# A two-block graph network on one core: edge lists on 128 partitions, ranks and scatters issued earlier, attention loops written out

## What was changed

Lists 0 and 1 lie on 128 partitions of 830 columns and a remainder of 10 edges, padded to 832 columns. One stage (`sorts`) does all three sorts, the layer norm statistics and the scatters of list 0, which read chunks of 16 columns from a ring of four. Ranks of list 0 come in two parts, 208 columns first. Scatters of lists 1 and 2 take positions and payload directly from the resident tiles and wait only for the scatters 32 ahead of them, without loops, without copies by SyncE and without the small GpSimd instruction that held each batch. Their shares by stage are new. `pipeline`, which all three attentions use, writes its groups out instead of looping.

```diff
-EP, ET = 125, 850
+EM = E0 // P
+EL = E0 - EM * P
+ET = 832
+AC = 16
+AR = 4
+EARLY = 208
+AHEAD = 16
...
-    def sort(self, which, scatter=None):
+    def sorts(self):
...
+            @block.gpsimd
+            def _(pool):
+                for n in range(2):
+                    pool.memset(key[:, n, EM:ET], 8191).then_inc(s_pad, 1)
+                last = pool.to_reg(NG0 * GE - 1)
+                pool.wait_ge(s_zero, 16)
+                for c in range(NC):
+                    j = c % AR
+                    pool.wait_ge(ld[j], 16 * (c // AR + 1) + (16 if c == NC - 1 else 0))
+                    pool.wait_ge(s_lo, c + 1)
+                    if c == 0:
+                        pool.wait_ge(s_pos0, 1)
+                    if c == EARLY // AC:
+                        pool.wait_ge(s_pos0, 2)
+                    for k in range(AC):
+                        t = c * AC + k
+                        pool.indirect_dma_start(
+                            out=self.attr_sorted, out_offset=bass.IndirectOffsetOnAxis(ap=pos0[:, t:t + 1], axis=0),
+                            in_=rows[:, j, k, :], in_offset=None,
+                            bounds_check=last, oob_is_err=False).then_inc(done[j], 16)
...
+                spread(0, i["src"])
+                sp.wait_ge(s_pad, 2)
+                rest(0, i["src"])
+                sp.dma_start(*self.repeated(self.attr_sorted, self.zattr[:, :])).then_inc(s_zero, 16)
+                for c in range(AR):
+                    chunk(c)
...
+                filled = self.fill(sp)
+                for c in range(AR, NC):
+                    chunk(c)
...
+                def ranks(lo, hi_, keep):
+
+                    mm, hh, rk = mask[:, lo:hi_], hi[:, lo:hi_], rank[:, lo:hi_]
+                    start = c.n
+                    with dve.Fori(0, NB // STEP) as t:
+                        for u in range(STEP):
+                            b = t * STEP + u
+                            c.n = start + 4 * b
+                            c(v.tensor_scalar(mm, hh, self.iota[:, bass.ds(b, 1)], None, ALU.is_equal))
+                            c(v.tensor_tensor_scan(rk, mm, zero[:, lo:hi_], base[:, bass.ds(b, 1)], ALU.add, ALU.add))
+
+                            if keep:
+                                v.tensor_scalar(base[:, bass.ds(b, 1)], rank[:, hi_ - 1:hi_], 0.0, None, ALU.add)\
+                                    .then_inc(s_c, 1)
+                            else:
+                                v.tensor_scalar(tiny[:, :], self.rowid[:, :], 0.0, None, ALU.add).then_inc(s_c, 1)
+                            c.n = c.n + 1
+                            c(v.copy_predicated(posf[:, lo:hi_], mm.bitcast(U16), rk))
...
+                    if g == 0:
+                        for n, (a, z) in enumerate(((0, EARLY), (EARLY, ET))):
+                            ranks(a, z, n == 0)
+                            v.tensor_scalar(pos0[:, a:z], posf[:, a:z], -1.0, None, ALU.add).then_inc(s_pos0, 1)
+                            dve.wait_ge(s_pos0, n + 1)
+                    else:
+                        ranks(0, cc, False)
...
+    def scatter_pool(self, pool, s):
+
+
+        g, lo, hi, done = s["g"], s["lo"], s["hi"], s["done"]
+        out = self.pay_sorted[g]
+        last = pool.to_reg(out.shape[0] - 1)
+        issued = [0, 0]
+        for n in range(hi - lo):
+            j = n // AHEAD % 2
+            if n % AHEAD == 0 and issued[j]:
+                pool.wait_ge(done[j], 16 * issued[j])
+            issued[j] += 1
+            pool.indirect_dma_start(
+                out=out, out_offset=bass.IndirectOffsetOnAxis(ap=self.pos[g][:, lo + n:lo + n + 1], axis=0),
+                in_=self.pay[g][:, lo + n, :], in_offset=None,
+                bounds_check=last, oob_is_err=False).then_inc(done[j], 16)
...
-    for it in range(-most, 2 * RING):
-        iteration(it)
-    with eng.Fori(2, n // RING - 1) as t:
-        for j in range(RING):
-            iteration(None, (t, j))
-    for it in range(n - RING, n - least):
-        iteration(it)
+    for it in range(-most, n - least):
         for ahead, part in parts:
...
-        k.sort([0])
-        k.sort([1, 2], scatter=(0, 0, ET, 17))
-        k.ln_stats(scatter=[(1, 0, 12, 6)])
+        k.sorts()
...
-            k.edge_sums(acc0, scatter=[(1, 12, 420, 17)])
+            k.edge_sums(acc0, scatter=[(1, 0, 384)])
...
-                k.norm_T(XT, scatter=[(1, 420, 436, 8)])
-                k.adapter(XT, acc0, scatter=[(1, 436, 588, 19)])
+                k.norm_T(XT, scatter=[(1, 384, 440)])
+                k.adapter(XT, acc0, scatter=[(1, 440, 588)])
...
-                              (i["L0_ffn_expert_w3"], i["L0_ffn_expert_b3"])], NX0, scatter=[(1, 670, ET, 18), (2, 0, 672, 16)])
+                              (i["L0_ffn_expert_w3"], i["L0_ffn_expert_b3"])], NX0, scatter=[(1, 738, ET), (2, 0, 560)])
...
-                k.gat_tables(layer, acc, m, adst, scatter=[(2, 688 + 96 * layer, 784 + 96 * layer, 8)])
+                k.gat_tables(layer, acc, m, adst, scatter=[(2, 584 + 104 * layer, 688 + 104 * layer)])
...
-            k.finish(acc, i["L1_gnn_bias"][1:2, :], scatter=[(2, 880, 928, 12)])
-        k.ln_stats(scatter=[(2, 928, 944, 8)])
+            k.finish(acc, i["L1_gnn_bias"][1:2, :], scatter=[(2, 792, 860)])
+        k.ln_stats(scatter=[(2, 860, 884)])
...
-            k.norm_T(XT, scatter=[(2, 944, 960, 8)])
+            k.norm_T(XT, scatter=[(2, 884, 940)])
...
-                k.router_tables(XT, acc, m, adst, scatter=[(2, 960, FT, 16)])
+                k.router_tables(XT, acc, m, adst, scatter=[(2, 940, FT)])
```

More of the change, by code:

```diff
@@ L53 @@
 PADROW = NB * P
-assert EP * ET == E0 and FP_ * FT == E1 and NG0 % RING == 0 and NG0 % DRING == 0 and NG1 % RING == 0 and NB % STEP == 0
+assert EM < ET and EL <= P and ET % AC == 0 and EARLY % AC == 0 and FT * P == E1 and NG0 % RING == 0 and NG0 % DRING == 0 and NG1 % RING == 0 and NB % STEP == 0
 class Chain:
@@ L144, in setup @@
         self.grp = [kp(f"grp{g}", [1, n], I32) for g, n in enumerate((NG0, NG0, NG1))]
-        self.pos = [kp(f"pos{g}", [P, n], I32) for g, n in enumerate((ET, ET, FT))]
+        self.pos = [None] + [kp(f"pos{g}", [P, n], I32) for g, n in ((1, ET), (2, FT))]
         self.pay = [None, kp("pay1", [P, ET, 2], I32), kp("pay2", [P, FT, 2], I32)]
@@ L194, in fill @@
         zpay = self.zpay[:, :, :].rearrange("p a b -> p (a b)")
[L195 to L198, removed]
+        for dst in self.pay_sorted[1:]:
+            loads.append(self.repeated(dst, zpay))
         loads.append((self.tab_gat[PADROW:PADROW + 1, :], self.zrow[:, :]))
@@ L202, in fill, with repeated @@
             sp.dma_start(to, what).then_inc(s_x, 16)
-        sp.wait_ge(s_x, 16 * len(loads))
-    def sort(self, which, scatter=None):
+        return 16 * len(loads)
+    def repeated(self, dst, z):
+        w = z.shape[1]
+        v = dst.rearrange("(p r) c -> p (r c)", p=P)
+        return v.rearrange("p (r w) -> p r w", w=w), z.unsqueeze(1).to_broadcast([P, v.shape[1] // w, w])
+    def sorts(self):
         nc, i = self.nc, self.i
@@ L211, in sort @@
         with ctx:
[L212 to L216, removed]
+            key, oth = sb("key", [P, 3, FT], I32), sb("oth", [P, FT], I32)
+            hi, mask = sb("hi", [P, FT], BF16), sb("mask", [P, FT], BF16)
+            posf, zero = sb("posf", [P, FT]), sb("zero", [P, FT])
+            rank = ps("rank", [P, FT])
             turned = ps("turned", [1, GC * P])
-            mi = sb("mi", [P, W], I32)
+            mi = sb("mi", [P, FT], I32)
             tot, base = sb("tot", [P, NB]), sb("base", [P, NB])
@@ L222, in sort @@
             lows = sb("lows", [P, P])
+            pos0, lo0 = sb("pos0", [P, ET], I32), sb("lo0", [P, ET])
+            rows = sb("rows", [P, AR, AC, ED + 1])
+            st, dl, var = sb("st", [P, NB, 6]), sb("dl", [P, NB]), sb("var", [P, NB])
             pre = ps("pre", [P, 2, NB])
-            s_key, s_c, s_tot, s_pre, s_gs, s_gt = (
-                sem(x) for x in ("s_key", "s_sort", "s_tot", "s_pre", "s_gsum", "s_gturned"))
-            block = ctx.enter_context(nc.Block())
[L227 to L232, removed]
+            s_pad, s_c, s_tot, s_pre, s_gs, s_gt, s_zero, s_lo0, s_pos0, s_lo, s_var, s_std = (
+                sem(x) for x in ("s_pad", "s_sort", "s_tot", "s_pre", "s_gsum", "s_gturned", "s_zeroed", "s_lo0", "s_pos0",
+                                 "s_lo", "s_var", "s_std"))
@@ new lines, in sorts @@
+            s_key = [sem(f"s_key{n}") for n in range(3)]
+            ld = [sem(f"s_attr{j}") for j in range(AR)]
+            done = sem.pool(AR)
+            NC = ET // AC
+            block = ctx.enter_context(nc.Block())
+            @block.gpsimd
[18 more added lines that the diff above has]
+                            bounds_check=last, oob_is_err=False).then_inc(done[j], 16)
+                for j in range(AR):
+                    pool.wait_ge(done[j], 16 * AC * (NC // AR))
@@ L234, in _ @@
             @block.sync
```

(152 more changed lines are left out.)

35 lines of the change are left out of this document (8 added, 27 removed).

## What the kernel has to compute

```python
x = x + L0_gnn(layernorm(x), (src, dst), edge_attr_32, ...)   # segment_sum of relu(attr @ W) by src
x = x + L0_ffn(layernorm(x), ...)                             # 6 experts, top 2
x = x + L1_gnn(layernorm(x), ..., src, dst)                   # 2 graph attentions, segment softmax by dst
x = x + L1_ffn(layernorm(x), ..., L1_ffn_edge_index)          # 4-head graph attention as router, 4 experts
```

## The kernel as it stood

| | before |
|---|---|
| time, median of 3 | 10,051.23 us (10,047.26 to 10,055.82) |
| profiled execution | 10,057.84 us, its span 10,055.8 us |
| busy | PE 61%, PEld 39%, DVE 54%, ACT 30%, POOL 64% |
| scatters of list 0 (L380, attr_sorted) | 850, 1,320 ns each |
| scatters of lists 1 and 2 (L380, pay_sorted) | 1,874, 1,096 ns each |
| gathers of the first two attentions (L671, tab_gat) | 2,048, 995 ns each |
| gathers of the third attention (L671, tab_rt) | 1,216, 949 ns each |
| instruction queues | 304 packets, 2.84 MB |

### Its profile

One profiled execution on the slowest core, in us unless ns is written; L12 is line 12 of the kernel. 1 busy time (PEld: TensorE's weight loads), 2 busy tenths in 40 slices (PEclk: granted clock), 3 DMA queues, 4 the chain that ended last, 5 costly groups with the idle time before them and its releaser, 6 DMA issues. The chain is left out here.

```text
span 10055.8 us, 144831 instructions
## 1 busy us (share of the span) xinstructions
PE 6109.4 (61%) x35637; PEld 3938.2 (39%) x35637; DVE 5459.0 (54%) x17908; ACT 2977.3 (30%) x7270; POOL 6420.8 (64%) x6186
## 2 busy tenths in 40 slices
PE   0000000943389920577777477777369999989798
PEld 0000000941145510355555355555235555544566
DVE  8884001942222200577777577777458787777222
ACT  0000000421122200233333133333146666666111
POOL 0688887887767776677777577777556666555000
PEclk9999999976689965798888688888655555555899
DMA  3111221210010000344445344444131111277000
GB/s 107 24 19 19 23 23 22 47 23 3 3 25 2 2 2 4 70 102 102 102 102 95 54 103 102 102 102 98 15 17 11 11 11 11 10 10 9 19 0 26
DMA packets 630176, 410.37 MB, mean 41 GB/s; under 512 B 455885, under 2 KB 558050, under 8 KB 629872
## 3 DMA queue, kind: packets, MB, share of 16 engines
q0 software_dynamic: 224384, 308.31, 20.6%
q1 hardware_dynamic: 367856, 81.73, 5.0%
q10 hardware_dynamic: 37632, 17.48, 0.7%
HBM read 345.99 MB, written 55.67 MB: 40 GB/s over the span
## 5 line engine op out<-in xcount | busy, mean ns | idle before, releaser
L671 POOL DMA_INDIRECT G<-tab_gat,pay x2048 | 2038.6, 995 | 705.6 <-issue 606.5
L380 POOL DMA_INDIRECT pay_sorted<-sl_row,sl_pos x1874 | 2054.4, 1096 | 560.9 <-issue 558.8
L671 POOL DMA_INDIRECT G<-tab_rt,pay x1216 | 1153.9, 949 | 795.4 <-PE pU L746 481.1
L380 POOL DMA_INDIRECT attr_sorted<-sl_row,sl_pos x850 | 1121.8, 1320 | 252.9 <-issue 252.9
L742 PE MATMUL pU<-G,PM 128*128 128x257 f32 x4096 | 1262.7, 461 | 3.6 <-DVE acc L990 3.5
L705 PE MATMUL pW<-aT,sel 12*128 12x512 bf16 (+1 forms) x1728 | 937.4, 542 | 292.2 <-DVE e L975 192.1
L742 PEld LDWEIGHTS pU<-G,PM 128*128 128x128 f32 x4096 | 881.6, 226 | 209.6 <-issue 20.7
L707 PE MATMUL pW<-low,Nm 128*128 128x128 bf16 x6912 | 945.6, 283 | 0.0
L893 DVE TENSOR_TENSOR_SCAN running<-pW,half 128x256 f32<-128x256 f32 x1216 | 739.9, 669 | 169.1 <-issue 154.3
L1053 DVE BATCH_NORM_STATS2 st<-X 128x6 f32<-128x256 f32 x192 | 63.1, 411 | 1351.8 <-PEq L112 1351.8
L707 PEld LDWEIGHTS pW<-low,Nm 128*128 128x128 bf16 x6912 | 535.1, 120 | 661.9 <-issue 661.9
(11 more groups left out here) (265 smaller groups left out, 11212.1 us busy)
## 6 DMA issues: line engine op xcount, KB each, us to landing
G<-tab_gat,pay POOLq DMA_INDIRECT x2048, 2.8
pay_sorted<-sl_row,sl_pos POOLq DMA_INDIRECT x1874, 2.1
G<-tab_rt,pay POOLq DMA_INDIRECT x1216
attr_sorted<-zattr SPq DMA_DIRECT2D x1, 16896.0 KB
rows<-attr_sorted ACTq DMA_DIRECT2D x256, 66.0 KB
attr_sorted<-sl_row,sl_pos POOLq DMA_INDIRECT x850, 2.8
sl_row<-in_edge_attr_dram SPq DMA_DIRECT2D x50, 265.6 KB
tab_gat<-rows SPq DMA_DIRECT2D x24, 518.0 KB, 3.8
```

Source lines behind the costliest of these rows:

```text
L380: pool.indirect_dma_start(out=out, out_offset=bass.IndirectOffsetOnAxis(ap=s["pos"][0:pp, j, k:k + 1], axis=0), in_=s["row"][0:pp, j, k, : ...
L671: pool.indirect_dma_start(out=G[:, j, k, :], out_offset=None, in_=table, in_offset=bass.IndirectOffsetOnAxis(ap=pay[:, g, k, 0:1], axis=0))\
```

## On the chip

The edit saved 7.0% of the run time.

The changed kernel takes 9,351.46 us (median of 4, 9,344.80 to 9,357.03) against 10,053.19 before in the same runs: a ratio of 0.9302 with a 95% interval of 0.9286 to 0.9319, or about 702 us less. Its profiled span is 9,347.5 us.

A forecast was written before the change was run, and what follows sets the result against it. It took GpSimd's queue of indirect scatters to set the pace from about 300 to 3,950 us; 630 us won by the experts' end, 20 and 45 by the loops, less 55 given back, were put at 9,430 us, between 9,270 and 9,600.

The forecast's parts named there:

- Which engine binds: From about 300 to 3,950 us GpSimd's queue of indirect scatters sets the pace; their number, cost and first start count.
- Cost of a scatter: Attribute and expert scatters: 1.49 us with issue on 125 partitions, 1.29 on 128; about 1.65 beside the sorts after the change.
- Start of the scatters: First scatter at about 160 us instead of 300, needing only counts and 208 columns of ranks; attribute scatters end near 1,390.
- Time lost at stage changes: Up to the experts' end: 100 us of stage changes lost as before, and some 30 us of imbalance.
- Given back ahead of the third attention: Short stages ahead of the third attention hold 232 instead of 144 scatters, costing about 55 us.
- Loops written out: Attention loops: about 20 us gained in the first two; 45 in the third, from 36 turns at about 1.2 us of TensorE.
- The feared wait for instructions: If straight-line code made engines wait 0.9 us in each of 816 groups, about 10,150 us; 3% chance of a slower kernel.

## Review

### Why the prediction was right, and which of its terms were off

The main cause of the 702 us is that GpSimd's queue of indirect scatters (some 2,350 ahead of the first attention) set the pace, and that one scatter became cheaper when lists 0 and 1 went from 125 to 128 partitions: 1,190 ns before, 973 ns after, and 1,190 ns again when only the scatters of these two lists were cut back to 125 partitions. That cut alone cost 350 us, half of the gain (9,719 us against about 9,369 for the changed kernel on the same chip, a time scaled from the chip of the result, with about 20 us of uncertainty).

- **Which engine binds: right.** The forecast read the end of the first experts, where the other engines did nothing for 380 us while GpSimd scattered on, as the sign that the number, cost and start of the scatters set the time. With the start alone put back by 156 us, the whole kernel became 131 us slower.
- **Cost of a scatter: right.** It was forecast at 1.29 us with its issue, and measured 973 ns and 0.30 us, 1.28. Beside the sorts about 1.65 was forecast and 1.62 measured (1,314 ns and 0.30). The reading behind it, 125 against 128 partitions, was an inference from two groups of rows that differed in more than that; scatters of nine sizes, mixed in one kernel, bore it out and sharpened it. The largest divisor of the count up to 16 (5 for 125, 16 for 128) sets the order, and the count divided by it gives 25 rows and 8. With the 13 ns a row estimated from those sizes (2,576 ns at 127 rows, 922 at 4), the difference of 17 rows makes some 220 ns, against 217 measured. The Trainium skill, page "DMA: Bandwidth & Descriptors", section "Why a DMA increments its semaphore by 16 and not by 1", says that a transfer is split over the largest number of engines up to 16 that divides the slowest dimension of both its sides, with 127 partitions on one engine as an example; it excepts some direct copies on trn2. The nine costs here agree with it, from 2,576 ns at 127 partitions to 922 at 64; no run shows on which engines the packets went.
- **Start of the scatters: right.** 160 us forecast, 162.0 measured; list 0 ended at 1,362 us, forecast 1,390.
- **Time lost at stage changes: mis-sized.** The forecast carried over the 100 us that the kernel before lost between stages, and added 30 for imbalance. Measured are 59 us from 1,370 to 3,230 us (all waits of GpSimd but its issue). The 100 us had been, in the waits of 1,700 to 3,960 us before, mostly the wait for the copies by SyncE which the change takes out. That wait stands at the small instruction that holds a batch, not at a scatter, and the forecast, which looked at what releases the scatters, kept it as a loss of the new kernel:

```profile
POOL sl_held L366 <- DMA sl_row<-pay: 97.0, 9, 28.1
```

- **Given back ahead of the third attention: mis-sized.** 55 us were forecast, without a working, and 102 measured (748 us ahead at the end of the second attention, 646 at the start of the third). The direction was right: 88 more scatters stand there. At 1.28 us they are 113, less the 10 us by which GpSimd's waits for SyncE's copies (60.9) exceeded its waits at the stages' starts after (8.5, 7.3, 4.7 and 29.8). The forecast has only about half of that.
- **Loops written out: right for the third attention, too small there, and not borne out for the first two.** 20 us in the first two attentions and 45 in the third were forecast. With the loops alone put back the kernel was 96 us slower, 78 of them in the third attention. VectorE lost 3.2 us at each turn, as forecast; TensorE did 3.5% fewer products in the same 1,000 us (8,385 instead of 8,687), which over 1,975 us is 69 of the 78. The first two attentions together took 2,918 us with the loops and 2,929 and 2,909 without, in two other runs on that chip. Between the kernels before and after they differ by 23 us (2,920 and 2,897), near the 20 forecast, but no run shows that the loops are the reason. The granted clock stayed at 0.50 in the third attention, as forecast.
- **The feared wait for instructions: did not come.** The instruction queues carried 6.61 MB instead of 2.84, yet TensorE was busy for 1,000.00 of 1,000 us within the third attention (6,800 to 7,800 us).

The parts measured singly, 350, 131 and 96 us, make 577 of about 703. The rest is read from the two traces and was not tried by itself: 36 fewer scatters (2,688 instead of 2,724, about 46 us at 1.28), and 81 us less of waits at the stages' starts over the whole run (235.0 us for SyncE's copies before; 60.2, 29.8, 26.9, 17.1, 12.9 and 7.5 after). Together with the 577 this makes 704. That it comes so close is partly luck, as each part measured singly is uncertain by about 20 us and nothing shows that the parts simply add.

The kernel came out 79 us below the forecast of 9,430. About 20 of these lie in the forecast itself: its terms (630 won up to the end of the experts, 20 and 45 by the loops, 55 given back) make 640 us, so 9,411. The other 60 are mostly two misses of opposite sign. At the first gather of the attentions the kernel was 725 us ahead and not 630, which is mostly the 71 us at the stage changes and the earlier end of list 0 (28); 47 us more were given back. The third attention brought 62 between the two traces instead of 45. That the total lay within 1% of the measured time is thus in part luck.

### What to carry to other kernels

Where one engine issues thousands of small indirect transfers, the count of partitions is a price per instruction. Choose one that 16 divides, or one with a large divisor up to 16, as 120 (1,012 ns) and 126 (1,033) show here, and pad the rest, even if that means padded rows. The three idle partitions here cost 217 ns on every undisturbed scatter and 350 us in all. Only scatters were tried with other counts, not gathers. A queue that sets the pace is worth starting on the first part of its input, as waiting for all 832 columns instead of 208 cost 131 us here; and when it has been shortened, look at what its share in the later stages costs, because 102 us were given back in stages too short to hide it.

### What the runs showed of the hardware that was not expected

- A scatter of 127 rows costs GpSimd 2,576 ns, one of 128 rows 1,035 in the same kernel and one of 64 rows 922: how the count divides matters far more than the count.
- During the sorts VectorE's scans hold up GpSimd's scatters, and its masked copies and counts do not. In 400 to 800 us a scatter took 1,314 ns on average, but those that started during a scan of the ranks took 2.26 us at the median and ended 0.76 to 0.79 us after the scan, while those that started during a masked copy or a count took 0.97, as with VectorE at rest. In 1,500 to 1,900 us, much of it beside the adapter's edge sums, in which VectorE is 96% busy, a scatter took 985. The Trainium skill, page "SBUF — State Buffer", section "Who interferes with whom", says that a VectorE instruction with two inputs in SBUF contends with a GpSimd instruction that reads SBUF. The traces agree that it depends on the instruction and not on the busy share: the sort's scan reads two tiles in SBUF (`mask`, `zero`), the masked copy one there and one in PSUM, the count one. The scans of the third attention, with one tile in PSUM and one in SBUF, do not lengthen the gathers beside them (0.94 us at the median). No run changed the scan's inputs alone.
- In the last 30% of the third attention, from about 8,040 us, the DMA engines' busy share rises from 0.13 to 0.89 while they move no more (12 and 11 GB/s), and the gathers' pace falls from 134 in 200 us to 121. Busy times in two stretches of the changed kernel:

```profile
7800.00:8000.00 200.00, 200.00 (x1752) 107.43 (x1750) 156.26 (x765) 141.89 (x436) 125.99 (x134) 0.50 0.13 12
...
8200.00:8400.00 200.00, 184.89 (x1561) 93.82 (x1560) 141.22 (x690) 127.30 (x390) 113.48 (x121) 0.50 0.89 11
```

The kernel before shows the same ahead of its own end of that attention. The last groups of that list are padding, whose gathers all read one table row. By 8,030 us 885 gathers had started, which is 221 groups of four, and with the reference's inputs at its default seed 222 of the 304 groups hold edges, so the rise begins where the padding does. That reading one row is what makes the packets slow is not shown.
